# Edge tables ahead of the row statistics, two transposes and the weight preparation one place later, and one power for two tiles

### What is the reference?

```python
xn = _layernorm(x)
# layer 0: edge sums by target, linear attention, then 8 experts (top 2)
x = x + relu(segment_sum(edge_weight * xn[src], dst) @ W + b) + linear_attention(xn)
x = x + moe(_layernorm(x))
# layer 1: edge sums, the mixer (attention by 32-wide heads, then an MLP of 1024), sliced attention
xn = _layernorm(x)
x = x + xn @ w1.T + segment_sum((xn @ w3.T + b3)[src], dst) @ w2.T
h = linear_no_attn(layernorm(xn)) + xn
x = x + gelu(layernorm(h, ln2) @ W1.T + b1) @ W2.T + b2 + h
x = x + slice_attention(_layernorm(x))
```

### What does the change do?

Four edits. At the start, VectorE turns the edge lists into indices before the statistics of the first block of rows, reads the tables back after the first block instead of the second, and the vectors after the second instead of the third. The preparation of the mixer's weights (w_ready) moves from the end of VectorE's fold stage into the first slot of the expert stage. In the expert stage the transposes of the normed rows and the product behind them move from slots 2 and 3 to slots 3 and 4 (with their evictions). In the mixer TensorE's transposes of the normed rows go behind the second MLP product, and GpSimd takes the power -1/2 of a step's two variances in one instruction of two columns instead of two of one column.

```diff
--- before.py
+++ after.py
@@ -157,8 +157,8 @@
         ksum = sb("ksum", [128, C, NB])
         small = sb("small", [128, 64])
         MV = sb("MV", [TK, T, 2])
-        st = sb("st", [TK, 2, 9])
-        st2 = sb("st2", [TK, 2, 9])
+        st_ = sb("st", [TK, 2, 2, 9])
+        st, st2 = st_[:, :, 0, :], st_[:, :, 1, :]
         qst = sb("qst", [TK, 2, 3 * H1])
         fsx = sb("fsx", [128, 4, D])
         rt = sb("rt", [TK, 2, 48])
@@ -381,7 +381,7 @@
         e_o = Signal("e_mixed", 2)
         e_dve = ctx.enter_context(nc.semaphore("e_dve"))
         e_h = Signal("e_sum", 1)
-        e_var, e_rstd = Signal("e_variance"), Signal("e_rstd")
+        e_var, ef_rstd = Signal("e_variance"), Signal("ef_rstd")
         e_yh = Signal("e_normed")
         e_T = Signal("e_transposed", 2)
         e_yT = Signal("e_yT", 1)
@@ -394,7 +394,7 @@
         f_o = Signal("f_message_rows", 2)
         f_dve = ctx.enter_context(nc.semaphore("f_dve"))
         f_x = Signal("f_stream", 1)
-        f_var, f_rstd = Signal("f_variance"), Signal("f_rstd")
+        f_var = Signal("f_variance")
         f_xs = Signal("f_normed")
         f_tT = Signal("f_x_transposed")
         f_xT = Signal("f_xT", 1)
@@ -718,10 +718,13 @@
                 fill(1, g)
 
             def e_step(now, nxt, gs, a, b, c, adds):
-                if a:
-                    rstd(st2[:, a[1]], f_var, f_rstd, 2 * a[0] + a[1])
-                if nxt:
-                    rstd(st[:, nxt[1]], e_var, e_rstd, 2 * nxt[0] + nxt[1])
+                for h, var in ((a, f_var), (nxt, e_var)):
+                    if h:
+                        pool.wait_ge(*var.done(2 * h[0] + h[1] + 1))
+                if a or nxt:
+                    w, lo, hi = (nxt or a)[1], int(not nxt), 1 + bool(a)
+                    nc.gpsimd.tensor_tensor(st_[:, w, lo:hi, 8], st_[:, w, lo:hi, 7], neghalf[:, 0:hi - lo], ALU.pow)\
+                        .then_inc(ef_rstd.s, 1)
                 for g in gs:
                     if g is not None and g + 2 < NG:
                         fill(1, g + 2)
@@ -956,12 +959,12 @@
                         tr(bank(4, NE, TK), rt[:, u, 0:NE]).then_inc(m_cT.s, 1)
                 if prv:
                     t = 2 * prv[0] + prv[1]
-                    if e == 2:
+                    if e == 3:
                         pe.wait_ge(*t_fs.done(t + 1))
                         if t:
                             pe.wait_ge(*t_x.done(t))
                         by_feature(6, XN[0:TK, t, :]).then_inc(t_T.s, 1)
-                    if e == 3:
+                    if e == 4:
                         pe.wait_ge(*t_Tc.done(t + 1))
                         two(bank(6, TK, 2 * D), t_fT, WA).then_inc(t_A.s, 1)
                 if not now and nxt:
@@ -1146,9 +1149,6 @@
                     f_bl(*b)
                 if now and gs[1] is not None:
                     group(1, gs[1])
-                if nxt:
-                    pe.wait_ge(*e_yh.done(n + 1))
-                    by_feature(0, e_yb[w]).then_inc(e_T.s, 1)
                 if c:
                     f_cs(b, *c)
                 if now:
@@ -1157,6 +1157,9 @@
                     for i in range(NHID):
                         ins = mm(bank(4, TK, D), e_gb[:, i, :], w2T[:, i, :], i == 0, i == NHID - 1)
                     ins.then_inc(e_y.s, 1)
+                if nxt:
+                    pe.wait_ge(*e_yh.done(n + 1))
+                    by_feature(0, e_yb[w]).then_inc(e_T.s, 1)
                 if c:
                     f_ct(*c)
                 if now and gs[2] is not None:
@@ -1656,14 +1659,14 @@
                                        op0=ALU.mult, op1=ALU.mult).then_inc(a_nm.s, 1)
 
             for b in range(NB):
+                if b == 0:
+                    indices()
                 block_stats(b)
                 if b == 0:
-                    indices()
+                    tables()
                 if b:
                     block_bias(b - 1)
                 if b == 1:
-                    tables()
-                if b == 2:
                     vectors()
             block_bias(NB - 1)
             v.tensor_scalar(RP1[:, :], LN[:, 0, :], 1.0, None, ALU.add).then_inc(a_r1.s, 1)
@@ -1775,7 +1778,6 @@
                 v.tensor_copy(r_b3b, wide(vT[:, V_B3:V_B3 + C], C, TK)).then_inc(w_b.s, 1)
 
             fold(0, 1, 32 ** -0.5, range(G0 - FOLD_GROUPS, G0))
-            w_ready()
             dve.drain().then_inc(phase, 1)
             dve.wait_ge(*ended(2))
 
@@ -1841,7 +1843,7 @@
                     dve.wait_ge(*t_rstd.done(t + 1))
                     v.tensor_scalar(XN[0:TK, t, :], Xt, MV[:, t, 0:1], LN[:, 0, one(t)], ALU.subtract, ALU.mult)\
                         .then_inc(t_fs.s, 1)
-                if e == 4:
+                if e == 5:
 
                     dve.wait_ge(*t_A.done(t + 1))
                     dve.wait_ge(*t_st[u].free(j))
@@ -1874,6 +1876,8 @@
                                            op0=ALU.mult, op1=ALU.add).then_inc(m_acc.s, 1)
                 if nxt and e == 0:
                     m_early(e, *nxt)
+                    if not now:
+                        w_ready()
                 if nxt and e == 7:
                     Xt = tile(X, 2 * nxt[0] + nxt[1])
                     dve.wait_ge(*m_b.done(2 * nxt[0] + nxt[1] + 1))
@@ -1999,7 +2003,7 @@
                     n, w = 2 * nxt[0] + nxt[1], nxt[1]
 
                     dve.wait_ge(*e_T.free(n))
-                    scaled(st[:, w], e_yb[w], e_hb[w], e_rstd, n).then_inc(e_yh.s, 1)
+                    scaled(st[:, w], e_yb[w], e_hb[w], ef_rstd, n).then_inc(e_yh.s, 1)
 
                     se.done(v.tensor_tensor(e_hb[w], e_hb[w], rows[:, 1, :], ALU.add))
                     se.end()
@@ -2028,7 +2032,7 @@
                     n, u = 2 * a[0] + a[1], a[1]
 
                     dve.wait_ge(*f_tok.free(n))
-                    scaled(st2[:, u], f_xsb[u], tile(X, n), f_rstd, n).then_inc(f_xs.s, 1)
+                    scaled(st2[:, u], f_xsb[u], tile(X, n), ef_rstd, n + LAG + 1).then_inc(f_xs.s, 1)
                 if now and gs[2] is not None:
                     next_and(1, gs[2])
             mixed(dve, e_step)
```

### Where does the old version spend its time?

One profiled execution on the slowest core, in us unless ns is written; L12 is line 12 of the kernel. 1 busy time (PEld: TensorE's weight loads), 2 busy tenths in 40 slices (PEclk: granted clock), 3 DMA queues, 4 the chain that ended last, 5 costly groups with the idle time before them and its releaser, 6 DMA issues. The chain is left out here.

```text
span 1679.9 us, 27062 instructions
## 1 busy us (share of the span) xinstructions
PE 1464.0 (87%) x9314; PEld 1263.9 (75%) x9314; DVE 909.3 (54%) x3010; ACT 538.7 (32%) x1463; POOL 1159.5 (69%) x1024
## 2 busy tenths in 40 slices
PE   1777799999999999999969788789899998999769
PEld 0666798889898888888736676678787887888557
DVE  5554465666566565656459832345565555555512
ACT  2531343334243343334323310123333333333210
POOL 4674878778787878874067777588877787777140
PEclk9998999999999999999989997789999999999969
DMA  6733333333333333331034333233323332333102
GB/s 159 195 86 86 84 79 86 82 80 86 81 85 82 84 81 85 82 84 40 7 102 107 85 79 87 58 81 79 81 73 78 77 81 75 80 78 81 44 9 74
DMA packets 133763, 136.22 MB, mean 81 GB/s; under 512 B 81741, under 2 KB 107103, under 8 KB 133627
## 3 DMA queue, kind: packets, MB, share of 16 engines
q0 software_dynamic: 108800, 109.79, 25.8%
q1 hardware_dynamic: 23624, 23.74, 4.9%
q10 hardware_dynamic: 1202, 0.95, 0.3%
HBM read 123.89 MB, written 9.60 MB: 79 GB/s over the span
## 5 line engine op out<-in xcount | busy, mean ns | idle before, releaser
L655 POOL DMA_INDIRECT big<-table,src_i x425 | 517.3, 1217 | 155.3 <-issue 97.6
L655 POOL DMA_INDIRECT KQ<-table,src_i x425 | 524.7, 1235 | 133.3 <-issue 112.4
L749 PE MATMUL pb<-stg,big 128*128 128x125 f32 x2400 | 318.7, 280 | 0.5 <-ACT stg L1240 0.5
L749 PEld LDWEIGHTS pb<-stg,big 128*128 128x128 f32 x2400 | 296.5, 195 | 7.0 <-issue 1.4
L749 PEld LDWEIGHTS pb<-onehot,big 125*128 125x128 f32 x1700 | 210.0, 196 | 42.5 <-DMA big<-table,src_i 33.1
L749 PE MATMUL pb<-onehot,big 125*128 125x96 f32 x1700 | 218.7, 280 | 25.9 <-DMA big<-table,src_i 24.4
L1350 ACT ACTIVATE stg<-pb,vT 128x125 f32<-128x125 f32 x400 | 124.0, 362 | 286.5 <-PE pb L749 286.2
L749 PEld LDWEIGHTS pb<-onehot,KQ 125*128 125x128 f32 x1700 | 202.0, 192 | 14.2 <-issue 10.8
L749 PE MATMUL pb<-big,stg 128*125 128x256 f32 x800 | 208.4, 384 | 0.4 <-ACT stg L1350 0.4
L749 PE MATMUL pb<-onehot,KQ 125*128 125x96 f32 x1700 | 202.2, 274 | 1.2 <-issue 0.6
L1873 DVE SCALAR_TENSOR_TENSOR X<-pb,rt,X 125x256 f32<-125x256 f32 x200 | 95.9, 480 | 115.0 <-PE pb L749 114.9
(11 more groups left out here) (281 smaller groups left out, 1892.7 us busy)
## 6 DMA issues: line engine op xcount, KB each, us to landing
KQ<-table,src_i POOLq DMA_INDIRECT x425, 4.2
big<-table,src_i POOLq DMA_INDIRECT x425, 4.1
big<-in_L_ffn_w_dram SPq DMA_DIRECT2D x2, 2048.0 KB, 14.9
table<-tq SPq DMA_DIRECT2D x25, 125.0 KB
out_dram<-stg SPq DMA_DIRECT2D x25, 125.0 KB
X<-in_x_dram SPq DMA_DIRECT2D x5, 560.0 KB
table<-XN SPq DMA_DIRECT2D x5, 560.0 KB
stg<-in_L_mix_W_dram SPq DMA_DIRECT2D x2, 1024.0 KB, 6.4
```

The lines of the kernel that those rows point to most:

```text
L655: nc.gpsimd.indirect_dma_start(out=rings[layer][i], out_offset=None, in_=table[layer], in_offset=bass.IndirectOffsetOnAxis(ap=src_i[:, c:c ...
L749: return pe.matmul(o, l, r, start=start, stop=stop, skip_group_check=True)
```

### How long did it take before?

| what | value |
|---|---|
| median of 3 runs | 1681.31 us |
| profiled execution | 1681.66 us, span 1679.9 us |
| PE busy | 1464.0 us (87%) |
| DVE busy | 909.3 us (54%) |
| ACT busy | 538.7 us (32%) |
| POOL busy | 1159.5 us (69%) |

### What happened to the run time?

Change in run time: +1.7%.

The changed kernel took 1708.91 us (median of 4 runs, 1707.3 to 1712.87) against 1681.2 us for the kernel before in the same comparison: a ratio of 1.0168, 95% interval 1.0139 to 1.0197. It is 28 us slower. Its profiled execution took 1708.3 us, with a span of 1706.6 us.

The account below looks back on a forecast made before the run. TensorE was taken to bound most of the kernel, with the edits acting where it stands still. Terms 4 + 3 + 7 + 0 = 14 us took 1681.3 to 1667 us, range 1652 to 1678.

Parts of the forecast that it names:

- a slot later most of each wait is covered: Expert slots: TensorE's 19.6 us of waits in six tiles for normed rows shrink by a third to a half, 7 us.
- The one rival named: Mixer transposes become extra TensorE work, 17 us over 25 steps; expert wait only moves; about 1691 us; slower by over 0.3%: 0.07.
- 4 us from VectorE's index work in idle time: Start: 4.5 us of index work moves into VectorE's idle time during row loading; everything behind starts about 4 us earlier.
- 3 us at the entry to the experts: Expert entry: TensorE's first products run in the 6.8 us drain wait, but weight transposes still wait; 3 us gained.
- Forecast was zero: Mixer: TensorE's wait mostly moves to the logits, transposes follow; one two-column power frees VectorE some 0.4 us earlier; zero gain.

### Why was the prediction wrong?

**Main cause.** The kernel became 28 us slower because the tail's product on TensorE, 1.88 us a tile, moved to slot 4 and there came to stand in TensorE's program behind the wait for the next tile's normed rows (the input of its router and experts), where it had stood in front of it. That wait ends when GpSimd has done two powers with five gathers between them, about 9 us in either kernel. In the old kernel TensorE had 12.5 us of work between the head's last product and the transposes of those rows, and the rows were ready just as it ended. In the changed kernel it has 10.8 us of work in front of rows that are ready after 11.9: it stands still for 1.1 us in most tiles and does the product afterwards. Over the stage this wait rose from 3.1 us in 2 tiles to 37.1 us in 22, and the stage grew from 618.3 to 646.4 us. Two runs show the cause: with the tail's moves alone in the old kernel it took 1710.04 us against 1680.16, and in the changed kernel with this product put back ahead of the wait, in the same slot, 1681.82. The Trainium skill, "TensorE: Matmul & The Clock Gate", section "Step-by-step: what each phase is for", says that matmuls stay in program order. The trace agrees: the product's input was ready at 464.42 us, and it ran at 469.37, right behind the transposes that had waited.

**The step that failed.** For the tail's transposes in the expert slots the prediction said that "a slot later most of each wait is covered", and counted 7 us gained; the stage lost 28.1 us. The wait that it looked at did go, from 19.6 to 2.7 us. It did not look at the place that the product behind the transposes would reach: what stands there in the program, and which wait the product had covered where it was. The one rival named, with the main loss in the mixer, did not have it either; its remark that the expert wait "only moves" comes nearest, for in five tiles it did, but it counted no loss there.

**The gain of that step is also next to zero.** With the product ahead of the wait, the later transposes leave the stage at 619.5 us against 618.3. TensorE's 22.7 us of waits for the two sets of normed rows become 20.3 us for them and for one-hots. The prediction had said that VectorE still stands in its wait and GpSimd gets no faster; TensorE meets them one place later.

**Start and entry: gained in the trace, not measurable in the time.** Forecast were 4 us from VectorE's index work in idle time and 3 us at the entry to the experts, where TensorE's first products run in the former wait for VectorE's drain. In the changed kernel's trace the first projections start 2.6 us earlier, the experts begin 8.6 us earlier, and the first table store of that stage comes 4.5 us earlier. With each edit alone in the old kernel that store came 1.8 us earlier (start) and 3.2 us earlier (entry), in one execution each: the entry was sized about rightly, the start too high. At the start the index work did leave the stretch between the first two blocks, but the first block's rows landed 0.4 us later in this execution (statistics from 16.79 us instead of 16.37), and the read-back of the vectors, now one block earlier, meets a wait of 1.37 us that the kernel before does not have (last line). It waits for TensorE's transposes of these vectors, which by the profile had waited 5.71 us for a transfer. The columns are start us, us, engine, line, operation, [idle before]; the changed kernel comes first, then the kernel before:

```profile
25.19 0.32 PE L756 MATMUL pb<-ident,vecs 38*128 38x38 f32 x1 [5.71 <-DMA b2row<-in_L_ffn_b_dram]
26.16 0.20 DVE L1623 COPY vT<-pb 128x38 f32<-128x38 f32 x1 [1.37 <-PE pb L756]
```

```profile
31.93 0.19 DVE L1620 COPY vT<-pb 128x38 f32<-128x38 f32 x1
```

In time the changed kernel without the tail's moves took 1678.18 us, a ratio of 0.9986 (0.9962 to 1.001), the old kernel with the start's edit alone 1.0 (0.9976 to 1.0024) and with the entry's edit alone 0.9989 (0.9961 to 1.0017). In the one profiled execution of each of these three the last stage began 9.9, 4.0 and 9.1 us earlier than in the kernel before and took 6.8 to 7.6 us longer (48.2 to 49.0 us against 41.4), which takes back most of it or more; what makes it long is open.

**Mixer: right.** Forecast was zero, because the wait would only move. The old kernel with the mixer's edits alone took 1682.27 us, a ratio of 1.0012 (0.9986 to 1.0038). In a step of the changed kernel TensorE no longer waits at the normed rows but 2.64 us at the logits that VectorE makes after them, with GpSimd late as before and one power of 0.73 us in place of two of 1.09. The columns of this timeline are start us, us, engine, line, operation:

```profile
1241.07 0.73 POOL L726 TENSOR_TENSOR st<-st,neghalf 125x2 f32<-125x2 f32 x1
1241.91 0.43 DVE L1513 TENSOR_SCALAR stg<-stg,st 125x256 f32<-125x256 f32 x1 [2.76 <-POOL st L726]
...
1243.45 1.09 PE L756 MATMUL pb<-ident,WV 125*128 125x125 f32 x4 [2.64 <-DVE WoT L2017]
```

### What carries over to other kernels?

Before work is moved to a later place on an engine that runs in program order, look at each wait that it crosses: work that was ready and stood ahead of a wait had covered it, and behind the wait it no longer does (here 1.1 us of a product of 1.88 us were laid bare in most tiles, and 28 us in all). A long chain on another engine that shows no wait may be hidden by an exact fit (here 12.5 us of work, with the rows ready just as it ended), and the table of waits does not show how close that fit is; the timeline of one round does. Within a slot, put what is ready ahead of what waits.

### What did the runs show of the hardware?

**The clock after a long wait.** In five tiles of the changed kernel the wait was about 4 us, and the work after it ran slower: there the product, 1.88 us elsewhere in the stage but for one tile at its end, took 2.81 to 3.62 us. In the windows view (busy us and instructions of each engine, then the granted clock) the 3.7 us after one such wait have a granted clock of 0.56, so most of them ran at the lower of the two levels, 1.2 GHz, where it was 1.00 before:

```profile
436.00:440.90 4.90, 0.95 (x5) 0.49 (x4) 0.54 (x3) 0.62 (x2) 4.05 (x5) 1.00 0.33 82
440.90:444.60 3.70, 3.69 (x7) 1.66 (x8) 2.49 (x8) 0.38 (x1) 3.09 (x3) 0.56 0.32 74
```

TensorE had been busy for 0.95 us of the 4.9 us before. The product took 3.44 us in this tile. Over the stage TensorE is busy 600.4 us instead of 593.8 for the same work, so about 6.7 of the 28.1 us are work that took longer and not waiting.

**The output stores.** The last stage has two buffers for output rows. In three profiled executions (the kernel before, and that kernel with the tail's or the mixer's edits alone) it took 41.4 to 41.5 us, 1.73 us a tile, and VectorE waited for a store once at most (1.4 us). In five, all of kernels with the start's or the entry's edit, it took 48.2 to 49.1 us, most tiles about 2.09 us, and VectorE waited 33 to 36 us in all for a buffer to come free. No one edit is common to these five: the start's edit alone and the entry's edit alone each have it. The cause was not found.
